# SyncE's transfers in attention: shift rows of a group in two DMAs instead of four, q and k of a half in eight loads instead of twelve and four stores instead of two

## The chip, the core and the metric

The kernel runs on one core of a Trainium2 chip. Its engines work side by side and are ordered by semaphores alone: TensorE (PE; its weight loads are shown as PEld), VectorE (DVE), ScalarE (ACT), GpSimd (POOL) and SyncE (SP), which here does nothing but wait and issue DMAs. The bytes are moved by 16 DMA engines. The metric is the device time of one execution in microseconds, the median of the runs shown.

## The reference

One transformer layer for x of 16 x 512 tokens with 256 channels:

```python
x = x + attn(layernorm(x))            # 16 heads of 16 channels, causal softmax
# inside attn: q, k are rotated by angles that depend on the head's index;
# att = softmax(where(causal, q @ k.T / 4, -inf)); y = att @ v; y @ W_proj + b_proj
x = x + moe(layernorm(x))             # 8 experts, the best 2 per token, and a shared one
# out = swiglu(x, shared) + sum over the token's 2 experts of w[e] * swiglu(x, e)
```

The change touches the attention alone.

## The kernel before

The attention walks over 16 batches of 512 tokens. A batch is cut into four groups (g) of four heads, and a group into five steps (s), so a body has 20 places (g, s). At each place every engine runs its piece of several batches at once; which piece stands where is written in a table of places (`QK_STORE`, `QK_LOAD`, `M_SP`, `XRES`, ...), and each engine runs its pieces in that order.

For one group: `scores` (TensorE) forms the products of q and k in `pair_s`; VectorE takes their row maxima (`row_max`, into `mx`), per query, head of the group and block of 128 queries; `maxima` (TensorE) transposes the 16 columns of `mx` at s = 0 of the next group, ScalarE writes them to `m_row` at s = 1 (`shift_rows`, semaphore `m_done`), and SyncE carries them at s = 2 into row 48 of each head's q operand (`load_shift`, semaphore `mrow_in`). Then `shifted` (TensorE) forms k times q once more with 49 rows in place of 48, so that the shift by the maximum is part of the product; its first piece, at s = 3, waits for `mrow_in`. ScalarE takes the exponential, GpSimd masks it, and `mix` multiplies it with v.

The operands `q_op` and `k_op` hold two heads in one column block: head a in partitions 64a to 64a + 48, as three blocks of 16 rows. q has its high half twice and then its low half (fp16), k has high, low, high. TensorE forms q and k of the next batch channel-wise, ScalarE and VectorE split them into `qkh` and `qkl`. To get from 128 channel rows to this layout they go through DRAM: per half j of the heads (0 to 7 and 8 to 15), `store_qk` writes them to `qk_d`, and `load_qk` fetches them back into `q_op` and `k_op` when the stores have landed (`qk_stored`); `scores` of groups 0 and 2 wait for `ops_in[j]`. Half 0 is stored at place (2, 3) of the batch before and loaded from (2, 3) on; half 1 is stored at (0, 2) of the batch itself and loaded from (0, 3) on. In SyncE's order, a group's `load_shift` at s = 2 of the next group stands behind whatever loads came earlier.

A load of before is one block of 16 rows: `heads` below is 16 x 4 x 512, four pieces of 1 KB for each of 16 partitions.

Of the kernel before, what the change touches and what calls it, by code (L numbers as in the profile page):

```python
# [6 lines left out]
F32 = mybir.dt.float32  # L7
F32R = mybir.dt.float32r
F16 = mybir.dt.float16
BF16 = mybir.dt.bfloat16  # L10
I32 = mybir.dt.int32
ALU = mybir.AluOpType
ACT = mybir.ActivationFunctionType
AX_X = mybir.AxisListType.X
RMAX = bass.bass_isa.ReduceOp.max

P = 128
# [27 lines left out]
def build(nc, x, w_attn, b_attn, w_proj, b_proj, ln_scale, ln_bias, gate_w, Wg, Wu, Wd, sWg, sWu, sWd, rope, out):  # L45
    NTOK, C = x.shape
    T = 512
    NB = NTOK // T
    NT = T // P
    H = 16  # L50
    HD = C // H
    GH = 4
    NG = H // GH
    UN = 5
    LOADS = 12 * 16
    MROWS = 4 * 16
    KR = 48

    E = Wg.shape[0]
# [13 lines left out]
    def scratch(name, shape, dt):  # L73
        return nc.dram_tensor(name, shape, dt, kind="Internal").ap()
# [3 lines left out]

    tok_d = scratch("tok_d", (P * BLOCKS, 2), I32)

    qk_d = scratch("qk_d", (2, 2, 4, P, T), F16)

    xv = x.rearrange("(b t p) c -> b p t c", t=NT, p=P)
    x1v = x1_d.rearrange("(b j t p) c -> b j p t c", j=2, t=2, p=P)
# [2 lines left out]
    with ExitStack() as ctx:  # L87
# [5 lines left out]
        def sb_a(name, shape, dt):  # L93

            return ctx_a.enter_context(nc.sbuf_tensor(name, shape, dt))
# [4 lines left out]
        pair_s = ctx.enter_context(nc.psum_tensor("pair_s", [P, 2, 512], F32))  # L100
# [3 lines left out]
        ps_s, ps_t, ps_o, ps_q, ps_m, ps_y = bank[0:2], bank[2:4], bank[4], bank[5], bank[6], bank[7]  # L104
# [6 lines left out]
        ident = sb("ident", [P, P], F32)  # L111
# [47 lines left out]
        q_op = sb_a("q_op", [P, 2, H // 2, T], F16)  # L159
        k_op = sb_a("k_op", [P, 2, H // 2, T], F16)  # L160
        m_row = sb_a("m_row", [NT * GH, 2, P], F16)
        v_op = sb_a("v_op", [P, 2, NT, H, 32], F32)
        mx = sb_a("mx", [P, 2, GH, NT], F32)
        prob = sb_a("prob", [P, 2, UN, 2, 512], F32)
        o_t = sb_a("o_t", [P, 2, NG, T], F32)
        rec = sb_a("rec", [P, 2, H], F32)
# [95 lines left out]
        ops_in = [S["ops0"], S["ops1"]]  # L262
        qk_stored = [S["qks0"], S["qks1"]]
# [182 lines left out]
        def _(sp):  # L446
# [3 lines left out]
            def store_qk(n, par, j):  # L450

                sp.wait_ge(S["qkl_done"], 4 * n + 2 * j + 2)
                sp.sem_inc(S["sp_passed"], 1)
                if some(LOADS * (n - 1)):
                    sp.wait_ge(ops_in[j], LOADS * (n - 1))
                    sp.sem_inc(S["sp_passed"], 1)
                for part, rows in enumerate((qkh, qkl)):
                    sp.dma_start(qk_d[par, part, 2 * j:2 * j + 2].rearrange("i p t -> p i t"),
                                 rows[:, 2 * j:2 * j + 2, :]).then_inc(qk_stored[j], 16)

            def load_qk(n, par, j, third, a):

                if third == a == 0:
                    sp.wait_ge(qk_stored[j], 32 * n + 32)
                    sp.sem_inc(S["sp_passed"], 1)
                    if some(UN * (4 * (n - 2) + 2 * j + 2)):
                        sp.wait_ge(S["t_in"], UN * (4 * (n - 2) + 2 * j + 2))
                        sp.sem_inc(S["sp_passed"], 1)
                row = 64 * a + HD * third
                for op, i, part in ((q_op, 2 * j, third == 2), (k_op, 2 * j + 1, third == 1)):  # L470
                    heads = qk_d[par, int(part), i].rearrange("(c a d) t -> a d c t", a=2, d=HD)
                    sp.dma_start(op[row:row + HD, par, 4 * j:4 * j + 4, :], heads[a]).then_inc(ops_in[j], 16)

            def load_shift(G, par, g):

                sp.wait_ge(S["m_done"], G + 1)
                sp.sem_inc(S["sp_passed"], 1)
                for h in range(GH):
                    row = 64 * (h % 2) + KR
                    sp.dma_start(q_op[row:row + 1, par, 2 * g + h // 2, :], m_row[NT * h:NT * h + NT, g % 2, :]  # L480
                                 ).then_inc(S["mrow_in"], 16)

            sp.dma_start(wa[:, 0:2, :], w_attn.rearrange("(k p) n -> p k n", p=P)).then_inc(S["w_in"], 16)
# [8 lines left out]
            sp.wait_ge(S["k_filled"], 1)  # L492
            for j in range(2):
                store_qk(0, 0, j)
                for third in range(3):
                    for a in range(2):
                        load_qk(0, 0, j, third, a)
            sp.dma_start(gate_t[:], gate_w).then_inc(S["misc_in"], 16)
            sp.dma_start(lns[:, 0], ln_scale).then_inc(S["misc_in"], 16)
            sp.dma_start(lns[:, 1], ln_bias).then_inc(S["misc_in"], 16)  # L500
# [14 lines left out]
            def body(b, par, cur, prev, prev2, nxt, nxt2):  # L515
                if nxt2:
                    sp.wait_ge(S["xn_done"], b + 1)
                    sp.sem_inc(S["sp_passed"], 1)
                    load_x(b + 2, par)
                for g in range(NG):  # L520
                    G = 4 * b + g
                    has1 = (cur or g < 1) and (prev or g >= 1)
                    for s in range(UN):
                        if s == M_SP and has1:
                            load_shift(G - 1, par if g >= 1 else 1 - par, (g - 1) % 4)
                        for j in range(2):
                            late = QK_LOW[2 * j + 1] < QK[2 * j + 1]
                            n, there = (b, cur and prev) if late else (b + 1, nxt)
                            npar = par if late else 1 - par
                            if there and (g, s) == QK_STORE[j]:  # L530
                                store_qk(n, npar, j)
                            piece = UN * g + s - (UN * QK_LOAD[j][0] + QK_LOAD[j][1])
                            if there and 0 <= piece < 6:
                                load_qk(n, npar, j, piece // 2, piece % 2)
                        if prev and (g, s) == XRES:
                            if some(2 * (b - 1)):
                                sp.wait_ge(S["x1_done"], 2 * (b - 1))
                                sp.sem_inc(S["sp_passed"], 1)
                            sp.dma_start(xres[:], xv[b - 1]).then_inc(S["res_in"], 16)
                        for j, bp in halves_here((g, s), ROWS_OUT, b, prev, prev2):  # L540
                            store_half(bp, j)

            batches(sp, body)

# [88 lines left out]
            n = TILES - 1  # L634
# [203 lines left out]
        def _(act):  # L838
# [17 lines left out]
            def qk_high(n, i, src=ps_q):  # L856

                act.wait_ge(S["qk_in"], 4 * n + i + 1)
                if some(32 * n):
                    act.wait_ge(qk_stored[i // 2], 32 * n)  # L860
                nc.scalar.activation(qkh[:, i, :], src[:], ACT.Identity,  # L861
                                     bias=bcol[:, i:i + 1]).then_inc(S["qkh_done"], 1)

# [24 lines left out]
            def shift_rows(G, half):  # L888

                act.wait_ge(S["m_in"], G)  # L890
                if some(G - 2):
                    act.wait_ge(S["mrow_in"], MROWS * (G - 2))
                nc.scalar.activation(m_row[:, half], ps_m[0:NT * GH, 0:P], ACT.Copy, scale=1.0 / SHIFT_UNIT
# [143 lines left out]
            last = 2 * DBL + SINGLE - 1  # L1037
# [3 lines left out]
        def _(dve):  # L1041
# [115 lines left out]
            def row_max(G, g, u):  # L1157

                dve.wait_ge(S["s_in"], UN * G + u + 1)
                if u == 0:  # L1160
                    if some(G - 1):
                        dve.wait_ge(S["m_in"], G - 1)
                dst = mx[:, g % 2]
                if u < 2:
                    last = nc.vector.tensor_reduce(dst[:, 2 * u:2 * u + 2, 3], pair_s[:], AX_X, ALU.max)  # L1165
                elif u < 4:
                    c = 2 * (u - 2)
                    nc.vector.tensor_reduce(dst[:, c:c + 2, 2], pair_s[:, :, 0:384], AX_X, ALU.max)  # L1168
                    last = nc.vector.tensor_reduce(dst[:, c:c + 2, 0], pair_s[:, :, 384:512], AX_X, ALU.max)
                else:  # L1170
                    last = nc.vector.tensor_reduce(dst[:, :, 1].rearrange("p (c a) -> p a c", a=2),
                                                   pair_s[:].rearrange("p a (c n) -> p a c n", c=2), AX_X, ALU.max)
                last.then_inc(S["max_done"], 1)

# [420 lines left out]
        def _(pe):  # L1595
# [70 lines left out]
            def scores(b, par, G, g, u):  # L1666

                if u == 0 and g % 2 == 0:
                    pe.wait_ge(ops_in[g // 2], LOADS * (b + 1))
                if some(UN * G + u):  # L1670
# [28 lines left out]
            def maxima(b, G, g):  # L1699

                pe.wait_ge(S["max_done"], UN * G)
                if some(G - 1):
                    pe.wait_ge(S["m_done"], G - 1)
                for j in range(2):
                    if g == (PROJ_B[j][0] + 1) % NG:
                        if some(2 * (b - 2) + j + 1):
                            pe.wait_ge(S["x1_done"], 2 * (b - 2) + j + 1)
                nc.tensor.transpose(ps_m[0:NT * GH, 0:P], mx[:, (g - 1) % 2].rearrange("p h t -> p (h t)"), ident[:]
                                    ).then_inc(S["m_in"], 1)

            def shifted(G, par, gg, u):

                if u == 0:
                    pe.wait_ge(S["mrow_in"], MROWS * (G + 1))
                if some(UN * G + u):
# [342 lines left out]
```

## Time and profile before

| | |
|---|---|
| median of 3 runs | 1791.45 us (1788.25 to 1792.32) |
| the profiled execution | 1793.92 us, of which the span of instructions is 1791.0 |
| attention | some 795 us of the span, about 46 us a batch |
| TensorE busy | 1612.8 us (90%), mean granted clock 0.975 |
| VectorE, ScalarE, GpSimd busy | 1168.5, 855.3, 779.8 us |
| HBM | 100.82 MB read, 60.30 MB written |

### The profile page before, as it was taken

Reading aid. Unit: us, or ns where it says so; the run is one execution under the profiler, and the core shown is the slowest. Engines: PE = TensorE matmul, PEld = TensorE weight load, DVE = VectorE, ACT = ScalarE, POOL = GpSimd, SP = SyncE. Lnnn points to the kernel's source line nnn. Section 1 sums busy time; section 2 is a strip of 40 time slices with the busy share of each in tenths; the row PEclk is TensorE's granted clock in tenths of the full one; section 3 lists DMA queues with packets and bytes.
Section 4 is the critical chain, followed back from the end, with each engine's and each line's share of the span. In section 5 each row is a group of like instructions: output and inputs, shape, how many; then the busy total and the mean of one; then the engine's idle time right before and its main releaser. Section 6 shows DMA issues by size and latency. Waiting matters only on the chain.

```text
span 1791.0 us, 45086 instructions
## 1 busy us (share of the span) xinstructions
PE 1612.8 (90%) x15313; PEld 1120.6 (63%) x15315; DVE 1168.5 (65%) x2062; ACT 855.3 (48%) x1273; POOL 779.8 (44%) x1005
## 2 busy tenths in 40 slices
PE   2589999999999999874998999989999999999996
PEld 2344555555545545432665566669999999999985
DVE  6568888888888888864358777864344444443432
ACT  1266666666666666652333223544444444444442
POOL 1023333333333333331200776625666666666652
PEclk9699999999999999996999999999999999999998
DMA  2322333333333333211635653223343343433432
GB/s 63 104 82 84 108 107 108 107 106 96 106 104 107 107 108 94 93 47 59 195 121 175 179 157 89 81 86 58 62 64 65 61 65 62 63 66 60 66 57 25
DMA packets 162563, 163.33 MB, mean 91 GB/s; under 512 B 23538, under 2 KB 153074, under 8 KB 162419
## 3 DMA queue, kind: packets, MB, share of 16 engines
q1 hardware_dynamic: 132210, 125.65, 23.1%
q0 software_dynamic: 30208, 35.81, 12.7%
q8 instruction: 84, 1.38, 0.3%
q14 instruction: 61, 0.49, 0.1%
HBM read 100.82 MB, written 60.30 MB: 90 GB/s over the span
## 4 chain that ended last, share of the span: by engine, by line
PE 69%; DVE 15%; issue 7%; ACT 3%; DMA 3%; SPq 2%; POOL 1%; DVEq 0%; POOLq 0%; ACTq 0%
PE bank L1615 22%; PE pair_s L1979 10%; PE pair_s L1615 7%; PE bank L1979 5%; PE pair_t L1979 5%; PE bank L1748 4%; PE pair_s L1675 4%; DVE mx L1165 3%; PE pair_t L1722 2%; PE pair_t L1968 2%; ACT qkh L861 2%; DVE mx L1168 2%; PE bank L1764 2%; DVE qkl L1077 1%; DMA k_op<-qk_d 1%
## 5 line engine op out<-in xcount | busy, mean ns | idle before, releaser
L884 ACT ACTIVATE prob<-pair_t 128x1024 f32<-128x1024 f32 x320 | 327.5, 1023 | 248.7 <-PE pair_t L1722 243.7
L702 POOL TENSOR_SCALAR_AFFINE_SELECT prob<-prob 128x256 f32<-128x256 f32 (+1 forms) x448 | 197.2, 454 | 470.5 <-ACT prob L884 468.9
L818 POOL DMA_INDIRECT out_x<-ysb,tok_rows x136 | 218.4, 1606 | 196.3 <-ACT ysb L1025 143.4
L1573 DVE SCALAR_TENSOR_TENSOR early<-pair_s,h_s,sg 128x512 f32<-128x512 f32 (+1 forms) x72 | 51.9, 721 | 249.1 <-PE pair_s L1979 249.1
L780 POOL DMA_INDIRECT tok_d<-tok_w,dest_i x128 | 126.1, 985 | 160.2 <-DVE dest_i L1424 121.5
L1979 PE MATMUL pair_s<-xt,wbuf 128*128 128x256 f16 (+1 forms) x1728 | 194.0, 267 | 2.0 <-DVE xt L1564 1.9
L1615 PE MATMUL bank<-wbuf,early 128*128 x1632 | 190.2, 273 | 0.9 <-ACT ysb L1025 0.8
L1748 PE MATMUL bank<-prob,v_op 128*32 128x512 f32 (+3 forms) x2048 | 181.8, 450 | 2.3 <-POOL prob L702 2.2
L1016 ACT CAST early<-early 128x512 f16<-128x512 f32 (+1 forms) x144 | 85.6, 594 | 196.8 <-DVE early L1573 196.8
L1615 PE MATMUL pair_s<-wsh,xt 128*128 128x512 f16 x768 | 179.3, 382 | 0.0
L1979 PEld LDWEIGHTS pair_s<-xt,wbuf 128*128 x1728 | 163.3, 98 | 22.1 <-issue 2.6
L1165 DVE TENSOR_REDUCE mx<-pair_s 128x2 f32<-128x1024 f32 x128 | 156.2, 1220 | 24.6 <-PE pair_s L1695 24.3
L799 POOL DMA_INDIRECT xrow<-xhl_d,tok_rows x136 | 136.5, 1004 | 75.5 <-issue 37.2
L1615 PEld LDWEIGHTS bank<-wbuf,early 128*128 128x128 f16 x1632 | 156.0, 98 | 19.4 <-issue 1.4
L1675 PE MATMUL pair_s<-k_op,q_op 48*128 48x512 f16 (+3 forms) x1024 | 127.6, 307 | 41.8 <-DVE mx L1165 19.6
L1675 PEld LDWEIGHTS pair_s<-k_op,q_op 48*128 48x128 f16 x1024 | 34.7, 94 | 162.5 <-DVE mx L1165 85.4
L1168 DVE TENSOR_REDUCE mx<-pair_s 128x2 f32<-128x768 f32 x128 | 122.1, 954 | 16.3 <-PE pair_s L1695 15.6
L1579 DVE TENSOR_TENSOR early<-early 128x512 f16<-128x512 f32 (+1 forms) x144 | 95.3, 662 | 55.1 <-ACT early L1016 49.5
L1722 PE MATMUL pair_t<-q_op,k_op 49*128 49x512 f16 (+3 forms) x1024 | 123.8, 299 | 1.9 <-ACT prob L884 1.7
L1615 PEld LDWEIGHTS pair_s<-wsh,xt 128*128 128x128 f16 x768 | 74.6, 98 | 75.3 <-issue 1.8
L1025 ACT ACTIVATE ysb<-bank,row_w 128x256 f32<-128x256 f32 x136 | 64.4, 473 | 88.1 <-PE bank L1615 87.9
L1979 PE MATMUL bank<-xt,wbuf 128*128 128x256 f16 (+1 forms) x864 | 103.1, 267 | 0.0
(259 smaller groups left out, 3034.4 us busy)
## 6 DMA issues: line engine op xcount, KB each, us to landing
q_op<-qk_d SPq DMA_DIRECT2D x192, 64.0 KB, 2.4
k_op<-qk_d SPq DMA_DIRECT2D x192, 64.0 KB, 2.4
x_in<-in_L_attn_x SPq DMA_DIRECT2D x16, 512.0 KB, 4.1
qk_d<-qkh SPq DMA_DIRECT2D x32, 256.0 KB, 2.3
qk_d<-qkl SPq DMA_DIRECT2D x32, 256.0 KB, 2.4
xres<-in_L_attn_x SPq DMA_DIRECT2D x16, 512.0 KB, 4.6
x_d<-x SPq DMA_DIRECT2D x32, 256.0 KB, 2.1
xhl_d<-xhl SPq DMA_DIRECT2D x32, 256.0 KB, 2.5
```

Of the source, the lines that this page charges most:

```text
L702: last = nc.gpsimd.affine_select(out=v, in_=v, compare_op=ALU.is_ge, fill=0.0, base=0, pattern=[[0, v.shape[1]], [1, P]], channel_multipli ...
L780: pool.indirect_dma_start(out=tok_d, out_offset=bass.IndirectOffsetOnAxis(ap=dest_i[:, t, k:k + 1], axis=0), in_=tok_w[:, t, k, :], in_off ...
L799: pool.indirect_dma_start(out=xrow[:, k % GATHERED], out_offset=None, in_=xhl_d, in_offset=bass.IndirectOffsetOnAxis(ap=tok_rows[:, k, 0:1 ...
L818: pool.indirect_dma_start(out=out, out_offset=bass.IndirectOffsetOnAxis(ap=tok_rows[:, k, 0:1], axis=0), in_=ysb[:, k % ROWS_AHEAD], in_of ...
L884: nc.scalar.activation(prob[:, half, u].rearrange("p a n -> p (a n)"), pair_t[:].rearrange("p a n -> p (a n)"), ACT.Exp, scale=exp_by).the ...
L1165: last = nc.vector.tensor_reduce(dst[:, 2 * u:2 * u + 2, 3], pair_s[:], AX_X, ALU.max)
L1168: nc.vector.tensor_reduce(dst[:, c:c + 2, 2], pair_s[:, :, 0:384], AX_X, ALU.max)
L1615: last = nc.tensor.matmul(out, a, m, start=(i == 0), stop=(i == n - 1))
L1675: nc.tensor.matmul(ps_s[a][:, lo:lo + P * (q + 1)], q_op[64 * a:64 * a + KR, par, pair, P * q:P * (q + 1)], k_op[64 * a:64 * a + KR, par, ...
L1722: last = nc.tensor.matmul(ps_t[a][:, lo:lo + n], k_op[rows, par, pair, P * k:P * (k + 1)], q_op[rows, par, pair, P * k:], start=start, sto ...
L1748: last = nc.tensor.matmul(ps_o[32 * h:32 * h + 32, P * k:], v_op[:, vpar, k, GH * gg + h, :], pr[:, unit, h % 2, lo:lo + n], start=(piece ...
L1979: last = nc.tensor.matmul(out[:, w * k:w * k + w], wbuf[:, a], xt2[:, par, x, 0:w], start=(i == 0), stop=(i == 3 * CC - 1))
```

## The change

The scratch `qk_d` is stored in another order: for each of the four 128-row pieces, first the 32 rows r of a pair of heads, then the four pairs c, then the tokens, so that what one partition of an operand needs lies in one run of 4 KB.

```diff
-    LOADS = 12 * 16
-    MROWS = 4 * 16
+    LOADS = 8 * 16
+    MROWS = 2 * 16
...
-    qk_d = scratch("qk_d", (2, 2, 4, P, T), F16)
+    qk_d = scratch("qk_d", (2, 2, 4, 2 * HD, 4, T), F16)
...
-        mx = sb_a("mx", [P, 2, GH, NT], F32)
+        mx = sb_a("mx", [P, 2, 2, 2, NT], F32)
...
                 for part, rows in enumerate((qkh, qkl)):
-                    sp.dma_start(qk_d[par, part, 2 * j:2 * j + 2].rearrange("i p t -> p i t"),
-                                 rows[:, 2 * j:2 * j + 2, :]).then_inc(qk_stored[j], 16)
+                    for i in (2 * j, 2 * j + 1):
+                        sp.dma_start(qk_d[par, part, i].rearrange("r c t -> c r t"), rows[:, i, :]
+                                     ).then_inc(qk_stored[j], 16)
...
-                row = 64 * a + HD * third
-                for op, i, part in ((q_op, 2 * j, third == 2), (k_op, 2 * j + 1, third == 1)):
-                    heads = qk_d[par, int(part), i].rearrange("(c a d) t -> a d c t", a=2, d=HD)
-                    sp.dma_start(op[row:row + HD, par, 4 * j:4 * j + 4, :], heads[a]).then_inc(ops_in[j], 16)
+                row = 64 * a if two else 64 * a + 2 * HD
+                for op, i in ((q_op, 2 * j), (k_op, 2 * j + 1)):
+                    heads = qk_d[par, :, i, HD * a:HD * (a + 1)].rearrange("s d c t -> s d (c t)")
+                    if two:
+                        halves = heads if op is k_op else heads[0:1].broadcast_to([2, HD, 4 * T])
+                    else:
+                        part = int(op is q_op)
+                        halves = heads[part]
+                    here = op[row:row + (2 * HD if two else HD), par, 4 * j:4 * j + 4, :]
+                    sp.dma_start(here.rearrange("d c t -> d (c t)"), halves).then_inc(ops_in[j], 16)
...
-                for h in range(GH):
-                    row = 64 * (h % 2) + KR
-                    sp.dma_start(q_op[row:row + 1, par, 2 * g + h // 2, :], m_row[NT * h:NT * h + NT, g % 2, :]
+                for a in range(2):
+                    row = 64 * a + KR
+                    sp.dma_start(q_op[row:row + 1, par, 2 * g:2 * g + 2, :], m_row[2 * NT * a:2 * NT * (a + 1), g % 2, :]
                                  ).then_inc(S["mrow_in"], 16)
...
-                            if there and 0 <= piece < 6:
-                                load_qk(n, npar, j, piece // 2, piece % 2)
+                            if there and 0 <= piece < 4:
+                                load_qk(n, npar, j, piece < 2, piece % 2)
...
-                    last = nc.vector.tensor_reduce(dst[:, 2 * u:2 * u + 2, 3], pair_s[:], AX_X, ALU.max)
+                    last = nc.vector.tensor_reduce(dst[:, :, u, 3], pair_s[:], AX_X, ALU.max)
```

A load takes two blocks of 16 rows at once where it can (both halves of k; the high half of q twice, by a repeated source), and one block for the third. The maxima are kept with the head's parity outermost, so that the rows of two heads with the same parity lie together in `m_row`. The other engines keep their instructions and their order; the waits for `qk_stored` count to 64 a batch in place of 32.

On SyncE's queue, before, half 0 of a batch, from the stores at (2, 3) on (`x_d` and `xhl_d` belong to the residual rows):

```order
L458 DMA qk_d<-qkh 128x2x512
L458 DMA qk_d<-qkl 128x2x512
L472 DMA q_op<-qk_d 16x4x512
L472 DMA k_op<-qk_d 16x4x512
...
L480 DMA q_op<-m_row 1x4x128 x4
L472 DMA q_op<-qk_d 16x4x512
L472 DMA k_op<-qk_d 16x4x512
L472 DMA q_op<-qk_d 16x4x512
L472 DMA k_op<-qk_d 16x4x512
```

Eight loads stand ahead of the shift transfers there (three pairs are left out) and four behind. The same place with the change:

```order
L459 DMA qk_d<-qkh 4x32x512 x2
L459 DMA qk_d<-qkl 4x32x512 x2
L479 DMA q_op<-qk_d 32x1x2048
L479 DMA k_op<-qk_d 32x1x2048
L479 DMA q_op<-qk_d 32x1x2048
L479 DMA k_op<-qk_d 32x1x2048
L479 DMA q_op<-qk_d 16x2048
L479 DMA k_op<-qk_d 16x2048
L479 DMA q_op<-qk_d 16x2048
L479 DMA k_op<-qk_d 16x2048
L487 DMA q_op<-m_row 1x8x128 x2
```

Now all eight loads, and so all bytes of the half, stand ahead of the group's shift transfers. The shapes are those of the side that is written.

## Rows read from the trace of the kernel before

**Rows 1.** The page, parts 1 and 3: busy times; the queue of SyncE.
```profile
PE 1612.8 (90%) x15313; PEld 1120.6 (63%) x15315; DVE 1168.5 (65%) x2062; ACT 855.3 (48%) x1273; POOL 779.8 (44%) x1005
...
q1 hardware_dynamic: 132210, 125.65, 23.1%
```

**Rows 2.** One batch: stretch, us, busy PE, PEld, DVE, ACT, POOL, PEclk, DMA share, GB/s.
```profile
426.00:472.00 46.00, 42.89 (x438) 23.39 (x437) 40.76 (x78) 30.40 (x43) 17.58 (x36) 1.00 0.34 105
```

**Rows 3.** Chain of waits, 60 to 790 us: total us, times, longest.
```profile
PE pair_s L1675 <- DMA k_op<-qk_d: 1.6, 3, 1.0
...
PEld pair_s L1675 <- DMA k_op<-qk_d: 4.3, 6, 1.5
PEld pair_t L1722 <- DMA q_op<-m_row: 0.3, 1, 0.3
...
SPq L477 <- ACT m_row L893: 204.0, 60, 10.7
```

**Rows 4.** Timeline of SyncE's queue in one batch: start, us, instruction.
```profile
412.16 0.37 SPq L458 DMA_DIRECT2D qk_d<-qkh  x1
...
415.45 0.32 SPq L472 DMA_DIRECT2D q_op<-qk_d  x1
...
419.99 2.43 SPq L480 DMA_DIRECT2D q_op<-m_row  x4
...
424.75 0.42 SPq L472 DMA_DIRECT2D k_op<-qk_d  x1
...
433.28 0.37 SPq L458 DMA_DIRECT2D qk_d<-qkh  x1
...
441.83 2.43 SPq L480 DMA_DIRECT2D q_op<-m_row  x4
```

**Rows 5.** Timeline of TensorE, that batch, and a product after an earlier idle time.
```profile
424.78 0.38 PE L1722 MATMUL pair_t<-q_op,k_op 49*128 49x512 f16 x2
...
428.68 0.39 PE L1675 MATMUL pair_s<-k_op,q_op 48*128 48x512 f16 x2 [0.17 <-DVE mx L1171]
...
447.13 0.38 PE L1722 MATMUL pair_t<-q_op,k_op 49*128 49x512 f16 x2
...
451.86 0.39 PE L1675 MATMUL pair_s<-k_op,q_op 48*128 48x512 f16 x2
...
121.13 0.39 PE L1675 MATMUL pair_s<-k_op,q_op 48*128 48x384 f16 x4 [2.46 <-DVE mx L1165]
```

**Rows 6.** DMA packets of three stretches: 783:791, 415.4:421, 411.9:415.4.
```profile
DMA packets 32, 0.00 MB, mean 1 GB/s; under 512 B 32, under 2 KB 32, under 8 KB 32
...
DMA packets 640, 0.52 MB, mean 94 GB/s; under 512 B 128, under 2 KB 640, under 8 KB 640
...
GB/s 47 257 363 398 351 351 386 386 386 375 386 351 374 386 374 363 269 328 328 375 398 374 374 374 374 375 375 374 398 386 398 386 375 164 24 0 0 0 0 0
DMA packets 1088, 1.05 MB, mean 300 GB/s; under 512 B 64, under 2 KB 1088, under 8 KB 1088
...
q1 hardware_dynamic: 1088, 1.05, 86.8%
```

**Rows 7.** The page, part 6: a load, a store, KB each, us to landing.
```profile
q_op<-qk_d SPq DMA_DIRECT2D x192, 64.0 KB, 2.4
...
qk_d<-qkh SPq DMA_DIRECT2D x32, 256.0 KB, 2.3
```

**Rows 8.** The stretch after that idle time, columns as in the second group.
```profile
122.40:125.80 3.40, 3.40 (x28) 2.07 (x20) 1.49 (x5) 0.53 (x1) 0.63 (x1) 0.50 0.83 216
```

**Rows 9.** The start: timelines of SyncE's queue, TensorE and VectorE.
```profile
43.31 0.38 SPq L458 DMA_DIRECT2D qk_d<-qkh  x1
...
53.97 0.60 PE L1675 MATMUL pair_s<-k_op,q_op 48*128 48x512 f16 x2 [6.63 <-DMA k_op<-qk_d]
...
61.03 0.61 PE L1675 MATMUL pair_s<-k_op,q_op 48*128 48x512 f16 x2 [6.35 <-DVE mx L1165]
...
73.71 0.74 DVE L1051 BATCH_NORM_STATS2 st<-x_in 128x6 f32<-128x256 f32 x2
```

More of the change, by code:

```diff
@@ L457, in store_qk, with load_qk @@
                 for part, rows in enumerate((qkh, qkl)):
-                    sp.dma_start(qk_d[par, part, 2 * j:2 * j + 2].rearrange("i p t -> p i t"),
-                                 rows[:, 2 * j:2 * j + 2, :]).then_inc(qk_stored[j], 16)
-            def load_qk(n, par, j, third, a):
-                if third == a == 0:
-                    sp.wait_ge(qk_stored[j], 32 * n + 32)
+                    for i in (2 * j, 2 * j + 1):
+                        sp.dma_start(qk_d[par, part, i].rearrange("r c t -> c r t"), rows[:, i, :]
+                                     ).then_inc(qk_stored[j], 16)
+            def load_qk(n, par, j, two, a):
+                if two and a == 0:
+                    sp.wait_ge(qk_stored[j], 64 * n + 64)
                     sp.sem_inc(S["sp_passed"], 1)
@@ L494, in _ @@
                 store_qk(0, 0, j)
-                for third in range(3):
+                for two in (True, False):
                     for a in range(2):
-                        load_qk(0, 0, j, third, a)
+                        load_qk(0, 0, j, two, a)
             sp.dma_start(gate_t[:], gate_w).then_inc(S["misc_in"], 16)
@@ L859, in qk_high @@
                 if some(32 * n):
-                    act.wait_ge(qk_stored[i // 2], 32 * n)
+                    act.wait_ge(qk_stored[i // 2], 64 * n)
                 nc.scalar.activation(qkh[:, i, :], src[:], ACT.Identity,
@@ L1164, in row_max @@
                 if u < 2:
-                    last = nc.vector.tensor_reduce(dst[:, 2 * u:2 * u + 2, 3], pair_s[:], AX_X, ALU.max)
+                    last = nc.vector.tensor_reduce(dst[:, :, u, 3], pair_s[:], AX_X, ALU.max)
                 elif u < 4:
-                    c = 2 * (u - 2)
-                    nc.vector.tensor_reduce(dst[:, c:c + 2, 2], pair_s[:, :, 0:384], AX_X, ALU.max)
-                    last = nc.vector.tensor_reduce(dst[:, c:c + 2, 0], pair_s[:, :, 384:512], AX_X, ALU.max)
+                    c = u - 2
+                    nc.vector.tensor_reduce(dst[:, :, c, 2], pair_s[:, :, 0:384], AX_X, ALU.max)
+                    last = nc.vector.tensor_reduce(dst[:, :, c, 0], pair_s[:, :, 384:512], AX_X, ALU.max)
                 else:
-                    last = nc.vector.tensor_reduce(dst[:, :, 1].rearrange("p (c a) -> p a c", a=2),
+                    last = nc.vector.tensor_reduce(dst[:, :, :, 1],
                                                    pair_s[:].rearrange("p a (c n) -> p a c n", c=2), AX_X, ALU.max)
@@ L1707, in maxima @@
                             pe.wait_ge(S["x1_done"], 2 * (b - 2) + j + 1)
-                nc.tensor.transpose(ps_m[0:NT * GH, 0:P], mx[:, (g - 1) % 2].rearrange("p h t -> p (h t)"), ident[:]
+                nc.tensor.transpose(ps_m[0:NT * GH, 0:P], mx[:, (g - 1) % 2].rearrange("p a c t -> p (a c t)"), ident[:]
                                     ).then_inc(S["m_in"], 1)
```

## The prediction

> **What bounds the kernel now.** I read the page first: TensorE is busy 90% of the span, and the DMA queue of SyncE (q1) holds its 16 engines 23.1% of it [rows 1]. So neither the number of transfers nor their bytes is a bound by itself; a transfer counts only where an engine waits for its landing. Then one batch of the attention loop as a stretch: of 46 us TensorE is 42.9 busy at full clock, VectorE 40.8 [rows 2]. TensorE is the bound there and has 3 us of air per batch, so a wait of TensorE that is longer than a microsecond or so is lost time. Third, what TensorE waits for in the loop: transfers of q and k cost it 1.6 us in three waits, shift rows one wait of 0.3 us on the weight loads [rows 3]. All that these transfers cost today is about 2 us of 1791. That is the whole prize.
>
> Fourth, the order of events in one batch. For heads 0 to 7 the stores are issued at 412.16, the loads from 415.45 on, and the shift rows of the next group at 419.99 [rows 4]; TensorE uses those shift rows at 424.78 and the loaded q and k at 428.68 [rows 5]. For heads 8 to 15: stores 433.28, shift rows 441.83, used at 447.13, q and k at 451.86 [rows 4, 5]. So from the stores' issue there are 12.6 and 13.9 us until TensorE needs the shift rows that are issued behind the loads. This is the place where the change can hurt.
>
> **The change part by part.** *Issue.* An issue takes some 0.4 us for a load or a store, and a group of four shift transfers 2.43 [rows 4]. Per half the change issues 2 more stores (+0.8) and 4 fewer loads (-1.6), per group 2 fewer shift transfers (-1.2). SyncE does not set the end: it waits for the max rows 204 us of the loop [rows 3]. The stores come right behind a group's shift transfers, so they start 1.2 us earlier.
>
> *How many DMA engines a transfer gets.* This decides, and the names of the transfers show it only indirectly. The four shift transfers of a group, alone in their stretch, are 32 packets: 8 each, of which 4 are the rows of 256 B that they move and 4 something smaller. Eight loads of q and k are 640 packets, 80 each: 64 rows and 16 small ones. Four stores (x1, its halves, qkh and qkl, 256 KB each) are 1088, 272 each: 256 rows and 16 small ones [rows 6]. I read the small packets as one closing packet on each engine that worked. Then the shift transfer, four rows outermost, ran on 4 engines, and the load (16 outermost) and the store (128 outermost) on 16. The outermost count sets the width. Now the new shapes: a store is written as 4 x 32 x 512, its source 128 partitions; the load of two row blocks reads 2 x 16 x 2048 into 32 partitions, outermost count 2; the load of one block has 16; a shift transfer has 8. No row shows two sides with different counts. The ends are 2 and 4 engines (the smaller count rules) or 16 (the larger does); I take the smaller, because a piece has to be whole on both sides and no piece number above 2 divides the source of the two-block load. The Trainium skill, "DMA: Bandwidth & Descriptors", section "Why a DMA increments its semaphore by 16 and not by 1", says that the number of engines is the largest one up to 16 that divides the slowest dimension of both sides, and that they are the lowest-numbered ones; by it the sum is the one below.
>
> Which engines? No row tells. Transfers of one shape are the same instruction to the queue, so I let all of them use the same ones; that they rotate is a rival.
>
> *The price on those engines.* In the stretch with the four stores 1088 packets took 86.8% of 16 engines for 3.5 us, 48.6 us, so 47.5 ns per row of 1 KB, small packets included [rows 6]. A new store moves 128 rows of 1 KB on 4 engines, 32 each, 1.5 us; four in a row are 6.1 us. A two-block load moves 32 rows of 4 KB on 2 engines, 64 KB each. At the rate of 1 KB rows (21.6 GB/s an engine) that is 3.0 us; at the highest slice of that stretch, 398 GB/s over 16 engines [rows 6], 2.6. I take 2.6: four are 10.4 us, and four one-block loads add 4 KB per engine each, 0.6 together: 11.0 us. What a transfer takes beside its packets: a store lands after 2.3 us, less 16 x 0.0475, is 1.55; a load after 2.4, less 4 x 0.0475, is 2.2 [rows 7].
>
> *The two chains.* First half: stores start at 412.16 - 1.2 = 410.96; x1 and its halves, issued just ahead, hold the engines about 0.6 us longer; landed at 410.96 + 1.55 + 6.1 + 0.6 = 419.2. The loads go out at 419.2 (before: 415.45) and the last is through at 419.2 + 2.2 + 11.0 = 432.4. The shift rows, ready at 419.99 [rows 4], are issued behind the loads on engines that still work through these; they land with them at 432.4, and TensorE wants them at 424.78: a stall of 7.6 us. Second half: 433.28 - 1.2 = 432.1, landed 439.7, through at 452.9, wanted at 447.13: 5.8 us. Together 13.4 us a batch; each half has 15 such rounds in the 16 batches: 201 us. q and k themselves, wanted at 428.68, are covered by the stall ahead of them.
>
> *The clock.* Early in the loop TensorE was idle for 2.46 us until 121.13 [rows 5], and a little later the granted clock was 0.50 for 3.4 us, with TensorE busy throughout [rows 8]. 3.4 us at the 1.2 GHz level are 1.7 us of work at 2.4 GHz, so 1.7 us lost per stall, 30 times: 51 us. Bounds: nothing (the low clock lies within the stall) and 3.4 us per stall.
>
> *What the stall gives back.* VectorE's backlog is cleared in it; TensorE's waits for VectorE are some 3 us a batch at most [rows 2], and I take 0.5 us per stall: -15 us (bounds 0 and 1.5 each).
>
> *The start.* First stores at 43.31, landed 51.0, loads through at 64.2, where the first scores ran at 53.97 and the second pair, held by VectorE, at 61.03 [rows 9]. The second pair now follows at 64.2 + 0.6 + 1.2 = 66.0: 5 us later. The second half's stores queue behind these loads until 63.2 and land at 70.2, its loads at 83.4; the third batch's x stands behind them and 1.5 MB of weights (2 MB over 16 engines at 24 GB/s: 5.5 us) and lands at about 88.9, while VectorE reads it at 73.71 [rows 9] + 5 = 78.7: another 10 us. Together 15 (bounds 5 and 20).
>
> *The maxima.* They write the same few elements to other addresses, from as many reads, and the transposition takes the same 16 columns: I put nothing. Should the strided write cost time, VectorE's 5 us of air in a batch [rows 2] hide it.
>
> **The sum.** 201 + 51 - 15 + 15, and the 2 us of waits for transfers that end anyway: +250. On this execution's own 1793.92 us (span 1791.0 and 2.9 around it) that is 2044; it lies 2.5 above the median of the runs, 1791.45, so 2041: I say 2040.
>
> **The rivals.**
> A, forecast: narrow transfers, always the same engines, shift rows behind them: 2040, its own range 1937 (no clock loss -51, 1.5 us given back -30, start 5 -10, 2.5 us a load -12) to 2145 (clock +51, 3.0 us a load +50). Chance 0.78.
> B, the other side: every transfer is still spread over 16 engines. Then all landings come as before or earlier: the loads end with eight transfers ahead of the shift rows, where now four follow them until 425.17 [rows 4], so the waits of 1.6 us for k vanish: 1790, at best 1787 if the weight loads' waits (4.3 us, [rows 3]) count whole. For it speaks that the bytes are equal and 768 KB per half over 16 engines need only 2 us; against it the 4 small packets of the shift transfers. The point that decides: the stores' and loads' time on the busiest engine, 17.1 us now, must fall under 9.5 us for the first half to fit its 12.6. The Trainium skill, same page, "Rules for kernel authors", advises to merge small transfers, since under 64 KB they are mostly overhead; by that rule alone B is the outcome. Chance 0.11.
> C, narrow, but each transfer on other engines: stores 1.5, loads 2.6 in parallel, all landed about 2 us later than in B: 1790 to 1800. Chance 0.04.
> D, narrow, same engines, but shift rows pass by the loads: then q and k decide: through at 432.4 and 452.9, wanted at 428.68 and 451.86: 3.7 + 1.0 a batch, 71 us, one clock loss a batch 26, start 15, waits -2: +110, 1901. Chance 0.07.
>
> **How the numbers follow.** 2040 is A's time. A's range holds nearly all of A, 0.74; with D, whose time lies below it, 0.81, so the range is 1890 to 2145. A measurement here tells about 0.2% (3.6 us) from no change. A, D and half of C are slower: 0.87; B is mostly within 0.2% (0.08) and faster for 0.03, the rest of C is within: same 0.10, faster 0.03.
>
> **What would show it.** In the profile after: two-block loads landing after 5 us or more in place of 2.4, stores after 4 to 7; TensorE and its weight loads waiting 5 to 8 us for the shift rows, about 30 times, at the pairs' first shifted product; the granted clock near 0.5 behind each; SyncE waiting about 8 us for the stores in place of 3; fewer closing packets, a store's 4 and a two-block load's 2. Wrong would be the whole of it if the new stores and loads still close on 16 engines, and A alone if TensorE waits for k instead of shift rows.

## The result: 2164 us, a fifth slower

The changed kernel takes 2164.42 us (median of 9 runs, 2153.45 to 2168.51) against 1790.44 us for the kernel before (10 runs, 1786.92 to 1795.55): a ratio of 1.2081 with an interval of 1.2058 to 1.2103, or 374 us more. The forecast was 2040 us with a range of 1890 to 2145.

The page of the kernel after, parts 1, 3 and 6 (part 6: KB of one transfer, us from issue to landing), answers to [rows 1]:

```profile
PE 1684.6 (78%) x15313; PEld 1152.8 (53%) x15315; DVE 1173.2 (54%) x2062; ACT 857.9 (40%) x1273; POOL 775.7 (36%) x1005
...
q1 hardware_dynamic: 109426, 125.63, 19.1%
...
x_in<-in_L_attn_x SPq DMA_DIRECT2D x16, 512.0 KB, 8.6
```

The bytes of q1 are the same, its packets fewer and its share of the engines smaller, and yet the kernel is a fifth slower. TensorE executes as many instructions as before, but is busy 72 us longer, and at 78% in place of 90%. So two things have to be found: time in which it waits, and time in which it is slower.

The waits of the kernel after (engine, line, releaser: us in total, times, longest) answer to [rows 3]:

```profile
PEld pair_t L1729 <- DMA q_op<-m_row: 290.3, 30, 11.9
PE pair_t L1729 <- DMA q_op<-m_row: 285.2, 30, 11.7
PE pair_s L1682 <- DMA k_op<-qk_d: 19.2, 1, 19.2
SPq L484 <- ACT m_row L900: 520.4, 33, 20.2
SPq L466 <- DMA qk_d<-qkl: 181.6, 32, 7.2
```

The weight loads and the matmuls wait in the same 30 places, so they count once: 285 us, 9.5 each, for the shift rows. The only wait for k that is left stands at the start. Where these 30 waits come from is read in one batch. SyncE's queue there, as in [rows 4]:

```profile
383.77 1.20 SPq L459 DMA_DIRECT2D qk_d<-qkh  x2
...
391.84 0.64 SPq L479 DMA_DIRECT2D q_op<-qk_d  x1
...
396.46 1.44 SPq L487 DMA_DIRECT2D q_op<-m_row  x2
...
417.08 1.18 SPq L459 DMA_DIRECT2D qk_d<-qkh  x2
...
425.38 0.64 SPq L479 DMA_DIRECT2D q_op<-qk_d  x1
...
430.02 1.44 SPq L487 DMA_DIRECT2D q_op<-m_row  x2
```

and TensorE's timeline, as in [rows 5]; in brackets the idle time before and what ended it:

```profile
407.78 0.61 PE L1729 MATMUL pair_t<-q_op,k_op 49*128 49x512 f16 x2 [10.12 <-DMA q_op<-m_row]
...
441.07 0.61 PE L1729 MATMUL pair_t<-q_op,k_op 49*128 49x512 f16 x2 [8.95 <-DMA q_op<-m_row]
```

From the first store's issue to the first load's, which waits for the stores' landing, are 8.07 and 8.30 us. From there to the use of the shift rows are 15.94 and 15.69. Each half is 24.0 us long. Without the stalls TensorE would have used the rows 24.0 - 10.1 = 13.9 and 24.0 - 9.0 = 15.0 us after the stores' issue: just the slack that the prediction worked out (424.78 - 410.96 and 447.13 - 432.1). The chain that sets the end, followed in the same stretch, shows the loop closed over these transfers (start, us):

```profile
385.58 6.10 DMA qk_d<-qkl
...
397.22 10.51 DMA q_op<-m_row
...
418.88 6.35 DMA qk_d<-qkl
...
430.78 10.24 DMA q_op<-m_row
```

What the engines of the DMA moved meanwhile is in three rows: the packets of 385.6 to 391.8, where the four new stores are alone, and the rate in 40 slices of that stretch and of 391 to 409, the loads and what runs beside them.

```profile
DMA packets 511, 0.52 MB, mean 84 GB/s; under 512 B 16, under 2 KB 510, under 8 KB 510
...
GB/s 92 99 73 106 86 99 92 86 86 178 86 99 92 86 86 92 73 93 92 86 106 92 92 106 86 99 106 79 106 106 79 106 106 79 86 33 20 0 0 0
...
GB/s 25 0 0 0 0 18 18 36 55 55 146 173 146 146 18 40 58 46 46 55 55 55 200 373 371 305 205 137 373 341 166 50 55 46 46 46 50 46 50 48
```

Four stores closed with 16 small packets, four each, and moved at 73 to 106 GB/s until they ran out (178 in one slice); before, 16 engines moved up to 398 [rows 6]. The loads run at 36 to 58 GB/s, two engines' worth, before and between the two stretches in which wide transfers run beside them (146 and 373 are these).

The stretches of that batch (us, busy PE, PEld, DVE, ACT, POOL, PEclk, DMA share, GB/s) answer to [rows 2, 8]:

```profile
381.24:451.77 70.53, 48.59 (x436) 26.02 (x436) 41.03 (x77) 30.42 (x43) 17.12 (x36) 0.83 0.23 68
407.80:411.20 3.40, 3.40 (x14) 1.45 (x14) 0.00 (x0) 2.05 (x3) 0.41 (x1) 0.50 0.06 22
411.20:414.60 3.40, 3.20 (x30) 1.74 (x33) 2.44 (x3) 2.00 (x3) 0.41 (x1) 0.90 0.00 0
441.00:444.50 3.50, 3.43 (x20) 1.90 (x22) 0.20 (x1) 1.56 (x2) 0.41 (x1) 0.50 0.01 4
444.50:448.00 3.50, 3.50 (x16) 2.34 (x13) 3.27 (x10) 1.54 (x2) 1.12 (x3) 0.50 0.00 0
448.00:451.50 3.50, 3.50 (x34) 1.46 (x32) 1.23 (x1) 1.56 (x3) 1.37 (x3) 0.80 0.02 5
```

A batch takes 70.5 us in place of 46.0. Behind each stall TensorE works at half clock (0.50, the 1.2 GHz level), with hardly a pause: behind the first for some 4 us, behind the second for over 8, since 0.80 in the last row is 0.50 for 1.4 of its 3.5 us. That is where the 72 us more of busy time come from: 2.4 per stall.

The start, from the timelines of TensorE, VectorE and SyncE, answers to [rows 9]:

```profile
68.01 0.61 PE L1682 MATMUL pair_s<-k_op,q_op 48*128 48x512 f16 x2 [19.18 <-DMA k_op<-qk_d]
...
95.78 0.75 DVE L1058 BATCH_NORM_STATS2 st<-x_in 128x6 f32<-128x256 f32 x2 [12.93 <-DMA x_in<-in_L_attn_x]
...
108.58 1.18 SPq L459 DMA_DIRECT2D qk_d<-qkh  x2
```

The first scores come 14 us later, VectorE waits 12.9 for the third batch's x, and the first stores of the loop go out at 108.58 where they went at 88.39: 20 us. Together 285 + 72 + 20 = 377; measured are 374.

### The profile page after: what moved, and what is told of

Its sections match the earlier page's. It is cut to its first block, busy times and chain, and to the rows that moved or that the text cites. A ratio compares the mean times of both kernels' runs of the same rounds, so it can differ in the third digit from the quotient of the medians.

```text
span 2164.2 us, 44894 instructions
## 1 busy us (share of the span) xinstructions
PE 1684.6 (78%) x15313; PEld 1152.8 (53%) x15315; DVE 1173.2 (54%) x2062; ACT 857.9 (40%) x1273; POOL 775.7 (36%) x1005
## 3 DMA queue, kind: packets, MB, share of 16 engines
q1 hardware_dynamic: 109426, 125.63, 19.1%
## 4 chain that ended last, share of the span: by engine, by line
PE 51%; DMA 24%; SPq 13%; issue 5%; DVE 5%; ACT 2%; POOL 1%; DVEq 0%; POOLq 0%; ACTq 0%
PE bank L1622 15%; DMA q_op<-m_row 14%; DMA qk_d<-qkl 9%; PE pair_s L1986 8%; SPq L479 6%; PE pair_s L1622 6%; PE bank L1986 4%; PE pair_t L1986 4%; SPq L487 3%; SPq L459 3%; PE bank L1790 2%; PE bank L1755 2%; PE pair_t L1729 2%; PE pair_s L1682 2%; PE pair_t L1975 1%
## 5 line engine op out<-in xcount | busy, mean ns | idle before, releaser
L709 POOL TENSOR_SCALAR_AFFINE_SELECT prob<-prob 128x256 f32<-128x256 f32 (+1 forms) x448 | 192.1, 443 | 848.0 <-ACT prob L891 848.0
L1729 PE MATMUL pair_t<-q_op,k_op 49*128 49x512 f16 (+3 forms) x1024 | 135.7, 322 | 286.9 <-DMA q_op<-m_row 285.2
L1729 PEld LDWEIGHTS pair_t<-q_op,k_op 49*128 49x128 f16 x1024 | 40.2, 97 | 295.1 <-DMA q_op<-m_row 290.3
L1755 PE MATMUL bank<-prob,v_op 128*32 128x512 f32 (+3 forms) x2048 | 194.2, 477 | 2.1 <-POOL prob L709 2.0
L1178 DVE TENSOR_REDUCE mx<-pair_s 128x4 f32<-128x1024 f32 x64 | 78.3, 1224 | 191.5 <-PE pair_s L1702 191.3
L1682 PE MATMUL pair_s<-k_op,q_op 48*128 48x512 f16 (+3 forms) x1024 | 134.1, 323 | 58.3 <-DVE mx L1172 28.0
```

Of the source, the lines that this page charges most:

```text
L709: last = nc.gpsimd.affine_select(out=v, in_=v, compare_op=ALU.is_ge, fill=0.0, base=0, pattern=[[0, v.shape[1]], [1, P]], channel_multipli ...
L1682: nc.tensor.matmul(ps_s[a][:, lo:lo + P * (q + 1)], q_op[64 * a:64 * a + KR, par, pair, P * q:P * (q + 1)], k_op[64 * a:64 * a + KR, par, ...
L1729: last = nc.tensor.matmul(ps_t[a][:, lo:lo + n], k_op[rows, par, pair, P * k:P * (k + 1)], q_op[rows, par, pair, P * k:], start=start, sto ...
L1755: last = nc.tensor.matmul(ps_o[32 * h:32 * h + 32, P * k:], v_op[:, vpar, k, GH * gg + h, :], pr[:, unit, h % 2, lo:lo + n], start=(piece ...
```

## The experiments

The theory, N: a transfer is spread over few engines because of the outermost count of its two sides, and the small shift rows stand behind the slow ones. Its rivals: it is the number and order of the transfers, not their width (M); or the layout of the maxima and the two-row shift transfers (L). Each kernel ran on one chip beside the kernel before, which took 1789.6 to 1791.6 us there.

**All transfers wide again, the counts of the change kept.** The rows of `qk_d` are interleaved, so that the two blocks of a load are the inner count (16 x 2) and the stores can have 128 outermost; for this the channels of q and k are permuted in the weights and the bias once, ahead of the loop.

```diff
-heads = qk_d[par, :, i, HD * a:HD * (a + 1)].rearrange("s d c t -> s d (c t)")
+heads = qk_d[par, :, i, 64 * a:64 * a + 64].rearrange("s (d c) t -> s d (c t)", c=4).rearrange("s d n -> d s n")
...
-halves = heads if op is k_op else heads[0:1].broadcast_to([2, HD, 4 * T])
+halves = heads if op is k_op else heads[:, 0:1].broadcast_to([HD, 2, 4 * T])
...
-for i in (2 * j, 2 * j + 1):
-    sp.dma_start(qk_d[par, part, i].rearrange("r c t -> c r t"), rows[:, i, :]
-                 ).then_inc(qk_stored[j], 16)
+sp.dma_start(qk_d[par, part, 2 * j:2 * j + 2].rearrange("i p t -> p i t"),
+             rows[:, 2 * j:2 * j + 2, :]).then_inc(qk_stored[j], 16)
...
```

> The change's counts of loads and shift transfers (8 and 2), two stores a half as before, but with the rows of an operand interleaved (row 2d + s instead of 16s + d) and the channels of q and k ordered so that every store has 128 and every load 16 or 32 rows outermost. Theory N (transfers with 2 or 4 rows outermost run on that few DMA engines, and this is the whole loss): TensorE's wait for shift rows, 285 us with the change, falls under 5 us and the time is that of before, 1790, between 1784 and 1796. Rival L (longer runs of 4 KB in DRAM, or eight loads ahead of the shift rows, are themselves slow): it stays over 1900.

Measured: 1792.82 us (12 runs), ratio 1.0011 (1.0002 to 1.0021). The one wait of TensorE's matmuls for these transfers that is left:

```profile
PE pair_s L1693 <- DMA k_op<-qk_d: 5.6, 1, 5.6
```

The two-block loads in a stretch of the loop from 393 to 399.1, by the list of DMA issues (KB, us to landing):

```profile
q_op<-qk_d SPq DMA_DIRECT2D x2, 128.0 KB, 2.7
```

No wait for shift rows is left, and k is waited for at the start alone. With the same number of loads and shift transfers the whole loss is gone, so M falls: width decides. It also shows what the change could bring: the waits for k in the loop, 1.6 us [rows 3], are gone, and the time is no shorter (0.1% longer, with the permuting in it). The Trainium skill, "DMA: Bandwidth & Descriptors", section "Rules for kernel authors", advises to coalesce many small transfers into large ones; here eight loads in place of twelve are worth nothing where both are hidden, and cost a fifth where the larger one loses its engines.

**The loads narrow, all else as in the run above.** One order is exchanged:

```diff
-....rearrange("s d n -> d s n")
+....rearrange("s d n -> s d n")
...
-halves = heads if op is k_op else heads[:, 0:1].broadcast_to([HD, 2, 4 * T])
+halves = heads if op is k_op else heads[0:1].broadcast_to([2, HD, 4 * T])
```

> As the kernel with all transfers wide, but the two outer counts of a two-block load stand the other way round, 2 x 16 in place of 16 x 2: same bytes, same pieces of 4 KB, same number of transfers. Theory N: loads take the 16 us from issue to the last landing that they take with the change, but start 3.3 us after the stores; shift rows come some 5 to 6 us late in each half: 30 x (5.5 + 2.3) and 12 us at the start, 2035 (1990 to 2080). Rival L, that the order of the rows in the source is nothing to the engines: 1790.

Measured: 1994.67 us (1989.16 to 1999.24), ratio 1.1129 (1.1103 to 1.1155). Waits:

```profile
PE pair_t L1740 <- DMA q_op<-m_row: 127.8, 30, 6.3
```

SyncE's queue and TensorE's timeline:

```profile
392.81 0.37 SPq L459 DMA_DIRECT2D qk_d<-qkh  x1
...
396.10 0.65 SPq L479 DMA_DIRECT2D q_op<-qk_d  x1
...
411.30 0.61 PE L1740 MATMUL pair_t<-q_op,k_op 49*128 49x512 f16 x2 [4.55 <-DMA q_op<-m_row]
```

The same bytes, rows and counts, with the 2 outside the 16 instead of inside, cost 202 us. From the loads to the shift rows are 15.2 us, near the 15.8 of the kernel after; the stores take 3.3. The half is 18.5 us long, the stall 4.55, and the slack again 13.9.

**The stores narrow, the loads wide.** The kernel after with only the loads' order exchanged:

```diff
-heads = qk_d[par, :, i, HD * a:HD * (a + 1)].rearrange("s d c t -> s d (c t)")
+heads = qk_d[par, :, i, HD * a:HD * (a + 1)].rearrange("s d c t -> d s (c t)")
...
```

> The change with interleaved operand rows: all loads have 16 rows or more outermost, the four stores keep 4. Theory N: stores land 8 us after their issue in place of 3.3, the loads then in some 6 us; shift rows are through about 15 us after the stores' issue, where TensorE wants them after 13.9 and 15.0: about 1 us of stall in half 0 and none to speak of in half 1, 1835 (1795 to 1870). Rival S (the stores' 5 us carry over whole, 30 times): 1940.

Measured: 1843.17 us (1842.67 to 1847.78), ratio 1.03 (1.0278 to 1.0323). The wait for the shift rows:

```profile
PE pair_t L1729 <- DMA q_op<-m_row: 34.3, 26, 3.1
```

The same places of the timelines of SyncE's queue and TensorE:

```profile
391.99 1.19 SPq L459 DMA_DIRECT2D qk_d<-qkh  x2
...
399.83 0.61 SPq L479 DMA_DIRECT2D q_op<-qk_d  x1
...
407.04 0.39 PE L1729 MATMUL pair_t<-q_op,k_op 49*128 49x512 f16 x2 [1.15 <-DMA q_op<-m_row]
```

The stores take 7.8 us as in the kernel after, and this half is 15.05 us long: 13.9 are covered, 1.15 are stall. The narrow stores alone cost some 52 us and the narrow loads alone some 203, together 255, but both at once 374: the 13.9 us of slack are there once, and what goes beyond them counts whole.

**The shift rows alone.** The kernel before with two shift transfers in place of four and the new layout of the maxima; q and k as they were.

```diff
-for h in range(GH):
-    row = 64 * (h % 2) + KR
-    sp.dma_start(q_op[row:row + 1, par, 2 * g + h // 2, :], m_row[NT * h:NT * h + NT, g % 2, :]
+for a in range(2):
+    row = 64 * a + KR
+    sp.dma_start(q_op[row:row + 1, par, 2 * g:2 * g + 2, :], m_row[2 * NT * a:2 * NT * (a + 1), g % 2, :]
...
```

> The kernel before with the shift rows of a group in two transfers and the maxima in the new order; loads and stores as before. Theory N: 8 engines each, 1.2 us less issue a group, nothing waits for it: 1790, within 0.2%. Rival M (the strided maxima cost VectorE, or two transfers of 8 pieces land later than four of 4): TensorE waits for shift rows or VectorE's maxima take longer than 1220, 954 and 1224 ns, and the time is over 1795.

Measured: 1790.48 us (12 runs), ratio 0.9988 (0.9976 to 1.0000). The maxima, as the page of this run groups them (busy us, mean ns):

```profile
L1165 DVE TENSOR_REDUCE mx<-pair_s 128x2 f32<-128x1024 f32 x128 | 156.3, 1221 | 24.1 <-PE pair_s L1695 23.9
```

In the kernel before the mean was 1220 ns. L falls: this part neither costs nor brings anything that can be told from no change.

**The shift rows through another queue.** The kernel after, but ScalarE issues the two shift transfers, behind the activation that makes the row, instead of SyncE behind the loads.

```diff
 # SyncE
-if s == M_SP and has1:
-    load_shift(G - 1, par if g >= 1 else 1 - par, (g - 1) % 4)
 # ScalarE, behind shift_rows(G, (g - 1) % 2)
+act.wait_ge(S["m_done"], G + 1)
...
+for a in range(2):
+    row = 64 * a + KR
+    act.dma_start(q_op[row:row + 1, par, 2 * g:2 * g + 2, :], m_row[2 * NT * a:2 * NT * (a + 1), g % 2, :]
+                  ).then_inc(S["mrow_in"], 16)
```

> The change, but the two shift transfers of a group are issued by ScalarE, on its own queue, right after it has written the rows; stores and loads stay narrow on SyncE's queue. Theory N (the shift rows are late because they stand behind the loads in the queue of the same engines): the wait for shift rows falls from 285 us to under 30; in its place TensorE waits for k and q at the first scores of a half, which are through some 24 us after the stores' issue and wanted after 17.7 (half 0) and 19.8 us (half 1): 6.3 + 4.2 a batch, 158 us, with 2.3 us behind each of 30 waits and 20 at the start 2038 (1980 to 2090). Rival E (the busy engines themselves delay any small transfer, on whatever queue): shift rows still 5 us late or more, 2150.

Measured: 1957.75 us (1955.41 to 1960.84), ratio 1.0936 (1.0913 to 1.096). Waits:

```profile
PE pair_s L1690 <- DMA k_op<-qk_d: 73.5, 29, 19.2
...
PE pair_t L1737 <- DMA q_op<-m_row: 37.3, 28, 2.7
...
SPq L517 <- DVE xhl L1242: 286.0, 32, 19.9
SPq L453 <- DVE qkl L1092: 199.5, 18, 36.9
```

Timeline of SyncE's queue and of TensorE:

```profile
382.42 1.17 SPq L459 DMA_DIRECT2D qk_d<-qkh  x2
...
398.46 0.39 PE L1737 MATMUL pair_t<-q_op,k_op 49*128 49x512 f16 x2 [1.07 <-DMA q_op<-m_row]
...
405.59 0.39 PE L1690 MATMUL pair_s<-k_op,q_op 48*128 48x512 f16 x2 [3.39 <-DMA k_op<-qk_d]
```

The waits for shift rows fall from 285 to 37 us, though the transfers and the engines' work are the same: most of the loss was that small transfers stood behind large ones in one queue. The run changes two things at once: the rows leave SyncE's queue, and they are issued earlier, 9.4 us after the stores (391.85) in place of 12.7 (396.46 in the kernel after). That the earlier issue alone does it is unlikely by the next run, where SyncE issues them 10.6 us after the stores and they are used only 1.1 us sooner than in the kernel after. Some of rival E is left: 37 us are more than the 30 expected, and the rows shown are used 6.6 us after their issue.

q and k now come late themselves, 23.2 us after the stores' issue, as the prediction's rival D has it, and cost 73.5 - 19.2 = 54 us in the loop. More was expected, 158 us, and 2038 us in all. What was left out is on SyncE's side: it waits for no max rows any more (520 us in the kernel after) but for what VectorE makes, `xhl` (286.0 us) and the low parts of q and k (199.5 us), so its stores go out earlier against TensorE's work. TensorE wants q and k 19.8 us after them in the half shown and 23.2 in the next one, where 17.7 and 19.8 were worked out. The Trainium skill, "DMA: Bandwidth & Descriptors", section "Rules for kernel authors", says that spreading transfers over issuing engines for bandwidth saves only issue time, as all use the same 16 engines. No run here speaks against that for bandwidth; what another queue did here was to shorten the waits for a small transfer behind a backlog, 285 to 37 us.

**The one-block loads behind the shift rows.** The forecast had 13.2 us from the loads' issue to the shift rows; it is 15.8. Two reasons are weighed: the wide one-block loads slow the narrow packets beside them (T1), or a narrow load has a time of its own that the forecast left out (T2).

```diff
-if there and 0 <= piece < 4:
+if there and piece in (0, 1, 4, 5):
```

> The change, but the four one-block loads of a half are issued behind the group's shift transfers, so that only the four two-block loads stand ahead of these. The loads ahead of the shift rows took 15.8 us from issue to landing where 13.2 were reckoned. Theory T1 (transfers on all 16 engines that run beside the narrow ones slow their packets): without the burst the loads take some 13.8 us, the stall falls from 9.5 to about 7.5 us and the time to 2100 (2085 to 2115). Theory T2 (the narrow loads take longer by themselves, in their first packet and their landing): only the four packets of 4 KB fall away, 0.6 us a stall, and the time is 2145 (2135 to 2160).

Measured: 2134.17 us (2129.19 to 2136.48), ratio 1.1925 (1.1903 to 1.1947). The wait for the shift rows:

```profile
PE pair_t L1729 <- DMA q_op<-m_row: 255.2, 30, 10.3
```

The first half of a batch on TensorE's timeline:

```profile
400.03 0.61 PE L1729 MATMUL pair_t<-q_op,k_op 49*128 49x512 f16 x2 [9.04 <-DMA q_op<-m_row]
```

1.0 us less per stall, 8.5: nearer T2's 8.9 than T1's 7.5. But this run doesn't exclude T1. The one-block loads left the path, yet still ran beside the narrow loads; the edit moved them in the queue, not in time.

**The one-block loads left out.** So they were taken away from the third batch on:

```diff
-if there and 0 <= piece < 4:
+if there and 0 <= piece < (4 if isinstance(n, int) and n < 2 else 2):
...
```

> The changed kernel, but from the third batch on the four loads of one row block per half are left out (the third row block of q_op and k_op keeps what the first two batches left there); so this run leaves out a part of the transfers and its output is not the reference's. The four two-block loads, 64 KB on each of two engines, are alone between the stores and the shift rows. It asks where the 2.6 us come from by which the loads took longer than the forecast (15.8 us from the loads' issue to the shift rows' use, against 13.2). T1, the wide loads that run beside the narrow ones slow their packets down: without them 2.2 + 10.4 + about 0.3 for the shift rows, 12.9 us, each stall 2.9 us shorter than the 9.5, 2165 - 87 = 2078 us (2060 to 2095). T2, a narrow load has a time of its own before its first packet and after its last, and its packets are no slower for the others: only the 0.6 us of the one-block loads' own packets go, 15.2 us, 2165 - 18 = 2147 us (2135 to 2160). Rival to both: the shift rows do not stand behind the loads, and nothing changes: 2164.

Measured: 2100.46 us (2100.05 to 2101.1), ratio 1.1723 (1.1685 to 1.1761). The wait for the shift rows:

```profile
PE pair_t L1732 <- DMA q_op<-m_row: 221.3, 30, 10.5
```

The first half of a batch on the timelines of SyncE's queue and TensorE:

```profile
382.60 0.64 SPq L482 DMA_DIRECT2D q_op<-qk_d  x1
...
396.48 0.61 PE L1732 MATMUL pair_t<-q_op,k_op 49*128 49x512 f16 x2 [7.98 <-DMA q_op<-m_row]
```

13.9 us from the loads to the shift rows, between T1's 12.9 and T2's 15.2, and 7.4 per stall: 2.1 less than in the kernel after. So the one-block loads cost 2.1 us and not 0.6: by this, some 1.5 of the missing 2.6 us are packets slowed by them, and the rest, about 1.0, is there without them. Neither forecast of the run came true.

The packets show both parts. The queue's packets (number, MB, share of the 16 engines) of 387.5 to 390 in this run, where the narrow loads are alone, and of 395.2 to 397.9 in the kernel after, where the one-block loads run beside them:

```profile
q1 hardware_dynamic: 34, 0.13, 12.8%
...
q1 hardware_dynamic: 141, 0.30, 47.3%
```

32 packets of 4 KB took 5.1 us of the engines' time, 0.16 each; in the second stretch 73 of them took 20.4, 0.28 each if the 68 small ones count as nothing. The rest is at the start of the narrow loads: the rate of 382.6 to 391 in this run, in 40 slices of 0.21 us:

```profile
GB/s 0 0 0 0 0 0 39 0 0 78 78 39 39 78 39 39 0 0 0 85 39 78 46 39 78 39 39 78 39 39 78 39 39 78 39 39 78 39 39 78
```

The first packets start some 1.4 us after the issue, and then no packet starts in two gaps of about 0.4 and 0.6 us, with nothing large beside them; together they are about as long as the missing 1.0 us. The first half of the next batch has one gap of 0.9 us there. Why these first packets are slow isn't shown, and what the wide transfers of x, which run beside the last of these loads, add isn't separated.

## Why the prediction was right in direction and mechanism, and too low in size

**The width of a transfer** (4 engines for a store, 2 for a two-block load, the smaller count rules): right. The packets of q1 show it for all of them: per half the prediction's reading has 12 x 80 + 2 x 272 + 4 x 2 x 8 = 1568 before, and after 4 stores of 128 + 4, 4 two-block loads of 32 + 2, 4 one-block loads of 16 + 16 and 4 shift transfers of 8 + 8, together 856. That is 712 fewer, 32 times: 22784, and 132210 [rows 1] less 109426 is 22784. The same reckoning gives 928, 912 and 872 a half for the kernels with all transfers wide, with narrow stores and with narrow loads, and their 111730, 111218 and 109938 packets are just that. The Trainium skill, "DMA: Bandwidth & Descriptors", section "Why a DMA increments its semaphore by 16 and not by 1", has that rule, the largest number up to 16 that divides the slowest dimension of both sides; this count agrees with it.

**Always the same engines** (rival C out): right; four loads in flight together move 40 to 58 GB/s, what one pair gives.

**The stores** land 8.25 us after the issue: 8.07, right in size, but partly by luck. For the second half, which has no transfers of x1 ahead, 7.6 were worked out and 8.30 came, so the 0.6 us put on those transfers are not what fills the 8.07.

**The slack** of 13.8 and 15.0 us until TensorE wants the shift rows: 13.9 and 15.0, right.

**The loads, through 13.2 us after their issue: the step that failed in size.** It is 15.8. The rate was right, 52 GB/s on two engines; wrong was that the one-block loads add only their own 0.6 us (they cost 2.1, as the run without them shows), and that the narrow loads' packets follow each other without a gap from the first on (about 1.0 us). With 0.3 us on average from the stores, a stall is 9.5 us and not 6.7, and the term of 201 us is 285.

**The clock**, 1.7 us lost per stall: 2.4, so 72 us in place of 51. The half clock that was read once behind a stall of 2.46 us [rows 8] lasted 3.4 us; behind the two stalls of 10.1 and 9.0 us shown above it lasts some 4 and over 8. The runs with other stalls fit: with the narrow loads alone, 4.3 us each, TensorE is busy 1682.2 us, 69 more than before over 30 stalls; with the narrow stores alone, 1.3 us each, 1625.4, or 0.5 per stall.

**What the stall gives back**, -15: the batch shown is longer by 24.5 us, its stalls are 19.1 and its busy time 5.7 more, so 0.2 us are given back and not 1.0.

**The start**, 15: 20, by the first stores of the loop.

**The maxima**, nothing: right, by the run with the shift rows alone.

In the sum 201 + 51 - 15 + 15 - 2 became 285 + 72 + 20 and some -3. The errors of more than a microsecond all go the same way, so they add up to 124 us. The range's upper end had the two-block loads at 3.0 us each and the clock's loss at its bound, but no term for other traffic beside the narrow loads, and none for slow packets at the start of a narrow load.

Of the rivals, B (all on 16 engines) is what the all-wide kernel shows, 1793, near the forecast of 1790; the point that decides, a half that fits its 13.9 us, held in every run (the 9.5 us there follow from the 13.8 of the earlier issue, not from the 12.6 named beside them). D is what happens when the shift rows get out of the queue, at 1958 for 1901.

## What to carry to other kernels

When transfers are merged, look at the outermost count of both sides of the new shape before their number: two blocks of 16 rows go over 2 engines with the 2 outside, and over 16 with the 16 outside, for the same bytes. A slow transfer that nobody waits for is still paid by the small urgent one behind it in the same queue; give that one another queue (285 us of waits became 37), or send it ahead of what can wait (the four one-block loads moved behind it gave back 1.0 us a stall). And count the slack from the first issue to the use once for the whole chain: below it everything is free, above it each microsecond counts, and here the half clock behind a stall added a quarter.

## What the runs showed of the hardware that was not expected

A 16-wide load of 64 KB slows narrow ones far beyond its own share: four of them, 0.6 us of packets on the two busy engines, cost 2.1 us per half (2164 against 2100 us), with 4 KB packets at some 0.28 us in place of 0.16. Large transfers pay too: x_in, wide as ever and half a megabyte, lands after 8.6 us in place of 4.1, which fits that its part on the two engines stands behind the loads. And issuing itself can take long: at the start the second half's two pairs of stores, issued while the first half's loads were under way, held SyncE's queue 3.00 and 5.57 us where such a pair takes 1.2:

```profile
57.25 3.00 SPq L459 DMA_DIRECT2D qk_d<-qkh  x2
60.29 5.57 SPq L459 DMA_DIRECT2D qk_d<-qkl  x2
```
